# Feed-forward of a Perceiver block: bias inside TensorE's sum, Gelu straight from PSUM, row scales in two chunks

### What is the reference?

```python
QB, EPS = 127.0, 1e-05
def bitlinear(x, W, b):
    w_scale = jnp.clip(jnp.mean(jnp.abs(W)), EPS, None)
    Wq = jnp.clip(jnp.round(W / w_scale), -1.0, 1.0) * w_scale
    x_scale = jnp.clip(jnp.max(jnp.abs(x), axis=-1, keepdims=True), EPS, None)
    xq = jnp.clip(jnp.round(x * (QB / x_scale)), -QB - 1.0, QB) * (x_scale / QB)
    return jnp.einsum('bnd,hd->bnh', xq, Wq) + b
...
h = _layernorm(x)
x = x + bitlinear(gelu_exact(bitlinear(h, W1, b1)), W2, b2)   # W1 1024 x 256, W2 256 x 1024
```

### Which lines change?

The first bias b1 is split in the query phase into three bfloat16 parts (each the rounding of what the parts before it leave) that go to DRAM, and is read back as nine rows b9 (the three parts, three times). VectorE splits 1/so1 (the reciprocal of the row's scale) in three bfloat16 parts too, each three times, as nine columns c9; a matmul with the identity turns them into rows r9T, four tiles at a time. A third matmul with nine rows of contraction then adds b1/so1 to each half of the first product in PSUM, and Gelu reads p1 directly with the scale so1; h1 and its VectorE operation are gone. q1T has two buffers. The second half of the pipeline (q2T, p2, y) lags one step more, and the order within a step is another on each engine. The row scales are worked out in two groups: tiles 0 to 3 ahead of the steps, tiles 4 to 15 inside step -1. GpSimd's additions are 16 of one tile instead of 4 of four, and begin after both groups. ScalarE runs one Gelu on 16 columns ahead of the steps. The hardware loop is written out as straight code.

```diff
...
+                    pool.wait_ge(in_b1, 16)
+                    pool.tensor_copy(b1_part[:, 0, :], b1[:]).then_inc(b1_ok, 1)
+                    pool.wait_ge(b1_ok, 1)
+                    pool.tensor_tensor(b1_rest[:], b1[:], b1_part[:, 0, :], ALU.subtract).then_inc(b1_ok, 1)
+                    pool.wait_ge(b1_ok, 2)
+                    pool.tensor_copy(b1_part[:, 1, :], b1_rest[:]).then_inc(b1_ok, 1)
+                    pool.wait_ge(b1_ok, 3)
+                    pool.tensor_tensor(b1_part[:, 2, :], b1_rest[:], b1_part[:, 1, :], ALU.subtract).then_inc(b1_ok, 1)
                 for m in range(4):
...
+        NA = 4
+        NB = NT - NA
+        GROUPS = ((0, NA), (NA, NT))
+        K9 = 9
...
-        b1 = sb("b1", [P, FH])
+        b9 = sb("b9", [K9, FH], BF16)
...
+        inv = sb("inv", [P, NT])
+        rest = sb("rest", [P, NT])
+        c9 = sb("c9", [P, NT, K9], BF16)
+        ident_b = sb("ident_b", [P, P], BF16)
+        r9T = sb("r9T", [K9, NT * P], BF16)
...
-        q1T = sb("q1T", [P, DC, P], BF16)
-        h1 = sb("h1", [P, 2, FH])
+        q1T = sb("q1T", [P, 2, DC, P], BF16)
...
+        pR = pt("pR", [P, 512])
...
         def steps(step):
-
...
+            for t in range(-3, NT + 4):
+                step(t, t % 2)
 
         def exists(t):
-            return not isinstance(t, int) or 0 <= t < NT
+            return 0 <= t < NT
 
         with nc.Block() as block:
 
             @block.sync
             def _(sp):
                 sp.dma_start(w1T[:], sh.w1T_dram).then_inc(in_wT, 16)
+                for i in range(3):
+                    sp.dma_start(b9[3 * i:3 * i + 3, :], sh.b1_dram).then_inc(in_b9, 16)
                 sp.dma_start(w2T[:], sh.w2T_dram).then_inc(in_wT, 16)
-                sp.dma_start(b1[:], a["b1"].partition_broadcast(P)).then_inc(in_b1, 16)
                 sp.dma_start(b2[:], a["b2"].partition_broadcast(P)).then_inc(in_b2, 16)
-
-                def step(t, b):
-                    if exists(t - 3):
-                        sp.wait_ge(y_ok, t - 2)
-                        sp.dma_start(out_rows[ds(t - 3, 1), :, :].rearrange("a p d -> p (a d)"), y[:, 1 - b, :]
-                                     ).then_inc(stored[1 - b], 16)
-                steps(step)(sp)
+                for t in range(NT):
+                    sp.wait_ge(y_ok, t + 1)
+                    sp.dma_start(out_rows[t], y[:, t % 2, :]).then_inc(stored[t % 2], 16)
                 for b in range(2):
                     sp.wait_ge(stored[b], 16 * (NT // 2))
 
             @block.gpsimd
             def _(pool):
                 pool.wait_ge(in_b2, 16)
-                for i in range(4):
-                    n = NT // 4
-                    x = sh.x[:, i * n:(i + 1) * n, :]
-                    pool.tensor_tensor(xb[:, i * n:(i + 1) * n, :], x, b2[:, :].unsqueeze(1).broadcast_to((P, n, D)),
-                                       ALU.add).then_inc(xb_ok, 1)
+                pool.wait_ge(xk1_ok, 2)
+                for t in range(NT):
+                    pool.tensor_tensor(xb[:, t, :], sh.x[:, t, :], b2[:, :], ALU.add).then_inc(pool_ok, 1)
 
             @block.scalar
             def _(act):
                 act.wait_ge(var_ok, 1)
                 act.activation(sd[:, :], var[:, :], ACT.Sqrt).then_inc(sd_ok, 1)
+                act.wait_ge(sd_ok, 1)
+                act.activation(so2[:, :], sd[:, :], ACT.Gelu)
+
+                def rows(n):
+
+                    act.wait_ge(r9_ps, n + 1)
+                    act.activation(r9T[:, n * 512:(n + 1) * 512], pR[0:K9, :], ACT.Copy).then_inc(r9_ok, 1)
 
                 def step(t, b):
                     if exists(t):
-                        act.wait_ge(h1_ok, t + 1)
+                        act.wait_ge(h_ps, t + 1)
                         wait(act, q2a_ok, t - 1)
-                        act.activation(ge[:, b, :], h1[:, b, :], ACT.Gelu).then_inc(ge_ok, 1)
+                        act.activation(ge[:, b, :], p1[:, :], ACT.Gelu, scale=so1[:, t:t + 1]).then_inc(ge_ok, 1)
+                    if exists(t - 3):
+                        act.wait_ge(q2T_ps, t - 2)
+                        wait(act, y_ps, t - 3)
+                        act.activation(q2T[:, :, :].rearrange("p j n -> p (j n)"), pT2[:, :], ACT.Copy,
+                                       bias=-ROUND).then_inc(q2T_ok, 1)
+                    if exists(t + 2):
+                        act.wait_ge(q1T_ps, t + 3)
+                        wait(act, h_ps, t + 1)
+                        act.activation(q1T[:, b, :, :].rearrange("p c n -> p (c n)"), pT1[:, 0:D], ACT.Copy,
+                                       bias=-ROUND).then_inc(q1T_ok, 1)
                     if exists(t - 1):
 
                         act.wait_ge(xk2_ok, t)
                         wait(act, q2_ok, t - 2)
                         act.activation(q2a[:, 1 - b, :], ge[:, 1 - b, :], ACT.Copy, bias=ROUND,
                                        scale=xk2[:, 1 - b:2 - b]).then_inc(q2a_ok, 1)
-                    if exists(t - 2):
-                        act.wait_ge(q2T_ps, t - 1)
-                        act.activation(q2T[:, :, :].rearrange("p j n -> p (j n)"), pT2[:, :], ACT.Copy,
-                                       bias=-ROUND).then_inc(q2T_ok, 1)
-                    if exists(t + 2):
-                        act.wait_ge(q1T_ps, t + 3)
-                        act.activation(q1T[:, :, :].rearrange("p c n -> p (c n)"), pT1[:, 0:D], ACT.Copy,
-                                       bias=-ROUND).then_inc(q1T_ok, 1)
-                steps(step)(act)
+                    if t == -2:
+                        rows(0)
+                    if 1 <= t <= NB // 4:
+                        rows(t)
+                steps(step)
 
             @block.vector
             def _(dve):
                 ts, tt, stt = dve.tensor_scalar, dve.tensor_tensor, dve.scalar_tensor_tensor
+                own_ = Chain(dve, own, 0)
+                own_.begin(0)
                 for t in range(NT):
-                    dve.bn_aggr(mv[:, t, :], sh.stats[:, t, :]).then_inc(mv_ok, 1)
-                dve.wait_ge(mv_ok, NT)
+                    own_(dve.bn_aggr(mv[:, t, :], sh.stats[:, t, :]))
+                own_.settled()
                 ts(var[:, :], mv[:, :, 1], LN_EPS, None, ALU.add).then_inc(var_ok, 1)
+                dve.tensor_copy(ident_b[:, :], sh.ident[:, :]).then_inc(identb_ok, 1)
                 dve.wait_ge(sd_ok, 1)
...
-                own_ = Chain(dve, own, OWN)
+                own_(dve.reciprocal(rstd[:, :], sd[:, :]))
+                own_.settled()
+                def scales(n):
+
+                    lo, hi = GROUPS[n]
+                    part = slice(lo, hi)
+                    for t in range(lo, hi):
+                        own_(ts(hn[:, t, :], sh.x[:, t, :], mv[:, t, 0:1], rstd[:, t:t + 1], ALU.subtract, ALU.mult))
+                    own_.settled()
+                    own_(dve.tensor_reduce(am1[:, part], hn[:, part, :], AX.X, ALU.max, apply_absolute_value=True))
+                    own_.settled()
+                    own_(ts(xs1[:, part], am1[:, part], Q_EPS, None, ALU.max))
+                    own_.settled()
+                    own_(dve.reciprocal(xr1[:, part], xs1[:, part]))
+                    own_(ts(so1[:, part], xs1[:, part], sh.wq[:, 0:1], None, ALU.mult))
+                    own_.settled(back=1)
+                    own_(ts(xk1[:, part], xr1[:, part], QB, None, ALU.mult))
+                    own_.settled(back=1)
+                    own_(dve.reciprocal(inv[:, part], so1[:, part]))
+                    own_.settled()
+                    dve.sem_inc(xk1_ok, 1)
+
+                def bias_rows(n):
+
+                    lo, hi = GROUPS[n]
+                    part, m = slice(lo, hi), hi - lo
+                    own_(dve.tensor_copy(c9[:, part, 0:3], inv[:, part].unsqueeze(2).broadcast_to((P, m, 3))))
+                    own_.settled()
+                    own_(tt(rest[:, part], inv[:, part], c9[:, part, 0], ALU.subtract))
+                    own_.settled()
+                    dve.tensor_copy(c9[:, part, 3:6], rest[:, part].unsqueeze(2).broadcast_to((P, m, 3))
+                                    ).then_inc(c9_ok, 1)
+                    dve.wait_ge(c9_ok, 2 * n + 1)
+                    tt(c9[:, part, 6:9], rest[:, part].unsqueeze(2).broadcast_to((P, m, 3)), c9[:, part, 3:6],
+                       ALU.subtract).then_inc(c9_ok, 1)
+                scales(0)
 
                 def step(t, b):
-
-                    if not isinstance(t, int):
-                        own_.begin(t - FIRST, before=ahead[0])
-                    if exists(t):
-
-                        dve.wait_ge(h_ps, t + 1)
-                        if isinstance(t, int) and t == 0:
-                            dve.wait_ge(in_b1, 16)
-                        wait(dve, ge_ok, t - 1)
-                        stt(h1[:, b, :], p1[:, :], so1[:, ds(t, 1)], b1[:, :], ALU.mult, ALU.add
-                            ).then_inc(h1_ok, 1)
```

(149 more changed lines are left out.)

13 lines of the change are left out of this document (3 added, 10 removed).

### Where does the old version spend its time?

One profiled execution on the slowest core, in us unless ns is written; L12 is line 12 of the kernel. 1 busy time (PEld: TensorE's weight loads), 2 busy tenths in 40 slices (PEclk: granted clock), 3 DMA queues, 4 the chain that ended last, 5 costly groups with the idle time before them and its releaser, 6 DMA issues. The chain is left out here.

```text
span 1180.6 us, 29634 instructions
## 1 busy us (share of the span) xinstructions
PE 1057.5 (90%) x10332; PEld 910.7 (77%) x10332; DVE 915.2 (78%) x2290; ACT 673.9 (57%) x1553; POOL 634.3 (54%) x696
## 2 busy tenths in 40 slices
PE   5799999999999999759999999999999999993666
PEld 4588888888888888648888888888888888882354
DVE  6667676777767777678798887979888797877896
ACT  5565565555556666347556474655647366550575
POOL 4766666666666777625537464553736445372000
PEclk9799999999999999969999999999999999998698
DMA  6111111111222220010000000000000000001001
GB/s 225 63 37 38 45 37 37 38 42 53 71 76 63 64 65 29 2 72 1 1 0 0 0 0 0 0 0 0 0 0 0 0 0 0 1 1 58 10 27 36
DMA packets 32825, 35.25 MB, mean 30 GB/s; under 512 B 13776, under 2 KB 22416, under 8 KB 32528
## 3 DMA queue, kind: packets, MB, share of 16 engines
q1 hardware_dynamic: 32784, 34.73, 9.8%
HBM read 31.57 MB, written 3.15 MB: 29 GB/s over the span
## 5 line engine op out<-in xcount | busy, mean ns | idle before, releaser
L1338 DVE SCALAR_TENSOR_TENSOR xc<-m_pC,conv_w,xc 128x248 f32<-128x248 f32 (+2 forms) x576 | 223.6, 458 | 10.7 <-ACT xc L1146 10.6
L666 ACT ACTIVATE prob<-a_pS,nmax 128x257 f32<-128x257 f32 x256 | 119.5, 473 | 176.4 <-DVE nmax L713 158.8
L1146 ACT ACTIVATE xc<-m_pC,conv_b,conv_w 128x256 f32<-128x256 f32 x192 | 97.9, 562 | 137.0 <-PE m_pC L1468 137.0
L1468 PE MATMUL m_pC<-m_xrTs,w_high 128*128 128x256 f32 x768 | 150.1, 298 | 17.5 <-DVE xc L1338 11.0
L1468 PEld LDWEIGHTS m_pC<-m_xrTs,w_high 128*128 128x128 f32 x768 | 115.2, 193 | 29.5 <-DVE xc L1338 14.5
L1057 POOL TENSOR_TENSOR wt<-gm,dec 128x512 f32<-128x512 f32 x64 | 89.6, 1404 | 81.3 <-DVE gm L1346 69.2
L65 POOL TENSOR_TENSOR kT<-kT_in,kT 128x257 fp32r<-128x257 f32 x128 | 88.8, 694 | 70.2 <-ACT kT L654 69.9
L1108 POOL TENSOR_TENSOR m_r<-las,upto 128x1024 fp32r<-128x1024 f32 x32 | 60.6, 1914 | 122.1 <-PE m_pT L1490 68.4
L1100 POOL TENSOR_TENSOR sz<-xc,sz 128x512 f32<-128x512 f32 x64 | 95.6, 1496 | 53.1 <-DVE xc L1359 52.5
L713 DVE TENSOR_REDUCE nmax<-a_pS 128x2 f32<-128x514 f32 x128 | 88.7, 693 | 38.8 <-PE a_pS L873 37.7
L65 POOL TENSOR_TENSOR ctxT<-ctxT_in,ctxT 128x512 fp32r<-128x512 f32 x64 | 75.9, 1186 | 74.4 <-DVE ctxT L60 74.4
(11 more groups left out here) (218 smaller groups left out, 2417.9 us busy)
## 6 DMA issues: line engine op xcount, KB each, us to landing
ctx_rows<-in_ctx SPq DMA_DIRECT2D x64, 256.0 KB, 2.7
w_stage<-in_in_w SPq DMA_DIRECT2D x8, 388.0 KB, 3.2
x_all<-in_x SPq DMA_DIRECT2D x4, 512.0 KB, 6.5
w<-in_w SPq DMA_DIRECT2D x2, 1024.0 KB, 9.8
w_out<-in_out_w SPq DMA_DIRECT2D x4, 512.0 KB, 3.8
sz<-in_in_w SPq DMA_DIRECT2D x2, 1024.0 KB, 6.0
out<-f_y SPq DMA_DIRECT2D x16, 128.0 KB, 1.7
w1T_dram<-w1T SPq DMA_DIRECT2D x1, 512.0 KB, 2.6
```

What stands on the lines that cost most here:

```text
L666: act.activation(prob[:, i, g, 0:S], pS[:, half, 0:S], ACT.Exp, bias=nmax[:, i, c, half:half + 1], accum_out=rsum[:, i, g:g + 1]).then_inc ...
L1146: act.activation(conv_out(j), pC[s % 2][:, i * W2:(i + 1) * W2], ACT.Identity, bias=conv_b[:, j:j + 1], scale=conv_w[:, j, TAPS - 1:TAPS]) ...
L1338: ins = stt(out, new, conv_w[:, j, TAPS - 1 - k:TAPS - k], out, ALU.mult, ALU.add)
L1468: ins = pe.matmul(pC[s % 2][:, i * W2:(i + 1) * W2], w[:, c, col:col + P].bitcast(F32R), xrTs[:, xp, c, :].bitcast(F32R), start=(n == 0 an ...
```

### How long did it take before?

| | us |
|---|---|
| time, median of 3 runs | 1185.39 (1183.63 to 1186.41) |
| the profiled execution's own time | 1182.29 |
| its span | 1180.6 |
| feed-forward, first operation to the end of the span | 1077.7 to 1180.6 |
| PE busy over the span | 1057.5 (90%) |
| DVE busy over the span | 915.2 (78%) |
| ACT busy over the span | 673.9 (57%) |
| POOL busy over the span | 634.3 (54%) |

### Did it help?

The edit hardly moved the run time (-0.36%).

| | before | after |
|---|---|---|
| time, median, us | 1184.2 (11 runs) | 1181.06 (11 runs, 1178.41 to 1182.59) |
| ratio, 95% interval | | 0.9964 (0.9952 to 0.9976) |
| span of the profiled execution, us | 1180.6 | 1180.7 |
| first operation of the feed-forward, us | 1077.74 | 1082.07 |
| from there to the end of the last y, us | 100.65 | 96.41 |

The kernel became 0.36% faster, 4.3 us by the ratio, where 9 us were forecast (the ratio is that of the means; the two medians lie 3.1 us apart). The two profiled spans are alike: the profiled execution of after took 1182.39 us, above its median, and its feed-forward began 4.3 us later. Times inside the feed-forward are therefore counted from its first operation.

What follows compares the result with a forecast made beforehand. The feed-forward bounds the end: VectorE in its opening and later steps, then ScalarE after the change. Gains of 6.5 and 5 us less 2.5 make 9 us, so 1176.4 us, range 1170.5 to 1181.0.

Steps and rivals of the forecast that it cites:

- opening: Feed-forward start: four tiles' scales first, GpSimd's additions later, bring the first Gelu maximum to about 1096 us, 6.5 us gained.
- steady steps: Ten steps between maxima at 1125.4 and 1168.1 us: ScalarE becomes the limit, 42.7 us falls to 37.5, 5 us gained.
- early steps: Early feed-forward steps at clock 0.50: third matmul (0.9 us a step), GpSimd's delays and row copies (1.3 us) lose 2.5 us.
- drain: Feed-forward after the last maximum: keeps its roughly 10 us.
- The query phase: Query phase: the four small operations on the bias stand off the path of the kernel's end.
- The way to a slower time: Feed-forward: fuller step keeps TensorE at 0.50 clock, 7 us instead of 4.5 a step, about 1204 us; chance of slower 0.03.

### Why the gain was half of the forecast

The forecast had the sign; 1181.06 us lies 0.06 us above its range of 1170.5 to 1181.0, and its gain was twice too large: 9 us against 4.3. The main cause of the small gain is that what the change won in the opening (4.6 us) and in the steady steps (5.65) it gave back, for the most part, in the early steps (4.25) and the drain (1.8). Against the forecast three terms missed by like amounts, opening 1.9 us, early steps 1.75 and drain 1.8, and the steady steps came 0.65 us better than their 5. All these times are of one trace of each kernel, counted from the first operation of the feed-forward; the rows are worked on in 16 tiles, and "maximum" is VectorE's row maximum behind Gelu.

- **Opening, forecast 6.5 us gained, measured 4.6.** The forecast had four tiles' row scales ahead of the first transposes and the other twelve behind them. The first transpose came 6.3 us after the phase's first operation, as forecast, and the maximum of tile 0 at 20.24 us instead of 24.88. The mechanism held: with the scales of all 16 tiles in one chunk that maximum came at 24.34 us and the kernel took 1188.8 us, which is 0.2% slower than before the change. The missing 2 us stand where GpSimd's additions now begin, at 1098.7 us: beside them VectorE's operations on the bias columns, hn and q1 took 0.67 to 0.85 us instead of 0.18 to 0.35. By the Trainium skill, SBUF — State Buffer, section "SBUF: two separate sides", GpSimd and some kinds of VectorE operations take a shared pair of ports in turn, each for a whole instruction. The trace agrees: two tiny VectorE operations took 2.04 and 2.26 us in the kernel before, beside GpSimd operations of 2.3 us, and 0.14 and 0.17 us in the one-chunk kernel, where GpSimd was still idle. The forecast put GpSimd's delay into the early steps; about 2 us of it fell into the opening.
- **Early steps (maximum of tile 0 to that of tile 5), forecast a loss of 2.5 us, measured 4.25.** This step failed in its mechanism. The forecast counted TensorE's extra work at the 0.50 clock, the copies' own 1.3 us and GpSimd, but not the order: ScalarE's copy of the bias rows stood ahead of the next Gelu and waited for the last matmuls of TensorE's step, and TensorE's next step waited for that Gelu. ScalarE stood 1.02, 4.73 and 5.25 us at these copies, and TensorE 1.72 us after each. With only the three copies moved behind the next Gelu, the first five steps took 18.65 us instead of 27.02, and the kernel 1173.7 us instead of 1181.1. Closing the gaps makes about 4.3 us of that; the rest goes with the clock, which in the stretch from 1110 to 1120 us was 0.88 of full instead of 0.50, and no run held the clock apart. The order alone does not make the loss, though: without the nine-row matmuls but with the copies in their old place the five steps took 18.94 us (and the clock was 1.00 in that stretch), with both edits 16.57. A late TensorE and a Gelu that waits for it make the loss together. The nine-row matmuls were also priced too low at the 0.50 clock, 0.9 us a step against 1.2 in the chain of waits (2.89 us for a tile's six first matmuls, 1.71 for four).
- **Steady steps (tile 5 to tile 15), forecast 42.7 us down to 37.5, measured 37.08, 5.65 us gained.** The size was right and the reason half right. VectorE was relieved (the scaled sum with the bias took 1.28 us a step), but the new limit is TensorE at 3.67 us, not ScalarE at 3.75. The forecast charged the nine-row matmuls 0.43 us a step; in the chain of waits p1's six matmuls take 1.61 us at full clock where four took 0.86, so they cost 0.75. With them left out the step is 3.43 us and the chain of waits runs over ScalarE, 0.32 us under its forecast of 3.75. And part of the gain may have nothing to do with the sum: writing out the loop in the kernel before, with nothing else changed, brought the step from 4.5 to 4.2 us and the kernel down by 4.0 us (1180.4 against 1184.3, of which the traces show 3.1 us in the feed-forward), as much as the entire change. In the ten steady steps of that kernel it saved 1.9 us; how much of the 5.65 us it makes in the changed kernel, where VectorE is no longer the limit, no run shows. The forecast named the loop's gaps in half a sentence and gave them no price.
- **Drain (maximum of tile 15 to the end), forecast unchanged, measured 1.8 us longer.** This term was put at nothing without a reason, and it failed. The second half of the pipeline lags one step more, so after the last maximum one more round of transposes, copy and second matmul is left. The chain of waits of the changed kernel shows such rounds:

```profile
1169.76 1.03 ACT f_q2T L1781
...
1170.84 1.05 PE f_p L1923 x8
1171.88 0.89 PE f_pT L1931 x8
...
1172.80 1.03 ACT f_q2T L1781
```

  One round is 3.04 us (1169.76 to 1172.80), ScalarE's copy, eight matmuls and eight transposes in a row, each waiting for the one before. The drain is only 1.8 us longer because the one of the kernel before was itself slowed: its granted clock was 0.50 from 1170 to 1176 us (1.00 from 1168 to 1178 in the changed kernel), and there the same matmuls and transposes took

```profile
1172.11 1.89 PE f_p L1877 x8
1174.00 1.72 PE f_pT L1895 x8
```

  which is 1.7 us more than 1.05 and 0.89. This reading is from the traces; no run gave the lag back.
- **The query phase, forecast free, about 0.7 us.** GpSimd is the last engine in that block, so its four small operations on the bias move the start of attention (23.9 us after the GpSimd operation ahead of them instead of 23.2; read from the traces, not tested). Moving the store of the bias parts ahead of the weight stores left the gap to attention at 3.06 us, as it was.
- **The way to a slower time**, TensorE at the low clock for most of the stage, did not come: the granted clock was 0.50 from 1110 to 1120 us and 0.94 from 1124 to 1155. It was not far off, as the version with one chunk of scales was slower than the kernel before, with a clock of 0.50 from 1110 to 1120 us and of 0.89 from 1124 to 1155.

### What carries over to other kernels?

When a small side job is put in the middle of a software pipeline, follow it round the ring of engines: a producer at the end of one engine's step and a consumer ahead of the next critical operation on another make a full round trip of what was pipelined, at no visible busy time. Put the consumer behind the critical operation, as late as the data's first use allows. Price each part of a bundle apart, the lag of a pipeline's second half too: here writing out a loop in the kernel before was worth the whole measured gain, and moving three copies of 0.6 us was worth 7 us more.

### What did the hardware show that was not expected?

- A matmul with nine rows of contraction and 512 columns saved nothing in this kernel, and cost more than a full one. In the chain of waits at full clock the four full matmuls of a tile took 0.86 us (0.21 each); with the two nine-row ones among them the six took 1.61 us: 0.32 for each nine-row one, and 0.54 instead of 0.43 for the pair of full ones behind it. The Trainium skill, TensorE: Matmul & The Clock Gate, section "Why this matters for your kernels", has a single matmul with 32 rows of contraction take the same time as one with 128; here one with nine rows, between full ones, took more, and the measurement decides. No run shows whether the nine rows or the change from full to short makes the difference.
- A hardware loop cost 0.3 us a step where VectorE was full (4.45 to 4.58 us a step; 4.21 with the loop written out and nothing else changed); the chain of waits of the kernel before has many issue pieces of 0.05 to 0.24 us there.
- Closing 1.72 us gaps of TensorE went with an earlier return of the clock (0.88 against 0.50 between 1110 and 1120 us), and the five early steps took 8.4 us less, where the gaps make about 4.3. That an order fault at low clock costs more than its gaps is argued from this pair of traces; the clock was not held apart.
